# Recurrent convolution: both directions in one set of TensorE rows, the input's share precomputed in bf16 parts

**Profile.** How to read it: one execution, slowest core, us unless ns; L and a number is a source line. 1 busy time by engine, 2 the same in 40 slices (tenths; PEclk the granted TensorE clock), 3 DMA queues, 4 the chain that set the end, 5 groups by cost and what they waited for, 6 DMA issues and landing times. The chain is left out here.

```text
span 7509.6 us, 170080 instructions
## 1 busy us (share of the span) xinstructions
PE 6514.4 (87%) x51873; PEld 4016.2 (53%) x51873; DVE 6491.9 (86%) x4454; ACT 4633.2 (62%) x10041; POOL 2796.1 (37%) x2188
## 2 busy tenths in 40 slices
PE   8999999999666688888888888888888888888867
PEld 3564547876222455555555555555555555555535
DVE  7888878887333799999999999999999999999962
ACT  7888778887455455555555555555555565555541
POOL 5555445554222433333333333333333333333300
PEclk9999999999767899999999999999999999999985
DMA  6666666666566211111111111111111111111153
GB/s 144 155 154 155 149 151 155 154 154 148 183 219 224 57 28 28 27 27 28 27 29 27 27 27 28 27 28 27 27 28 27 27 27 27 28 27 28 27 168 111
DMA packets 919116, 589.56 MB, mean 79 GB/s; under 512 B 682445, under 2 KB 807277, under 8 KB 918381
## 3 DMA queue, kind: packets, MB, share of 16 engines
q1 hardware_dynamic: 918397, 581.03, 32.3%
HBM read 161.99 MB, written 146.15 MB: 41 GB/s over the span
## 5 line engine op out<-in xcount | busy, mean ns | idle before, releaser
L1040 DVE TENSOR_TENSOR_SCAN states<-decay,enter_ps 128x1024 f32<-128x1024 f32 x2048 | 4463.6, 2261 | 106.3 <-ACT enter_ps L946 101.5
L857 PE MATMUL enter_ps<-s_steps,s_tokens 128*128 128x128 bf16 (+1 forms) x16384 | 2132.5, 310 | 551.4 <-DVE states L1040 525.5
L857 PEld LDWEIGHTS enter_ps<-s_steps,s_tokens 128*128 128x128 bf16 (+1 forms) x16384 | 1589.3, 129 | 1672.5 <-DVE states L1040 1608.6
L931 ACT ACTIVATE decay<-rate_ps 128x504 f32<-128x504 f32 x4096 | 2196.5, 588 | 80.6 <-PE rate_ps L835 5.6
L997 POOL TENSOR_SCALAR s_wide<-s_rates,mask 128x512 bf16<-128x512 bf16 (+1 forms) x1088 | 1619.6, 1506 | 303.9 <-PE rate_ps L835 283.0
L835 PE MATMUL rate_ps<-s_wide,s_decays 128*128 128x256 bf16 x8192 | 1323.7, 284 | 22.3 <-POOL s_wide L997 21.6
L946 ACT COPY enter_ps<-states 128x16 f32<-128x16 f32 x1920 | 363.2, 189 | 1585.8 <-PE enter_ps L857 1585.8
L243 POOL TENSOR_TENSOR entered<-gates 128x512 f32<-128x512 f32 x512 | 900.3, 1758 | 888.3 <-ACT gates L203 888.3
L881 PE MATMUL y_ps<-states,spread 128*32 128x512 f32 x8320 | 1121.1, 611 | 23.0 <-issue 23.0
L1003 POOL COPY spread<-s_readout 128x64 f32<-128x64 f32 (+1 forms) x272 | 63.6, 234 | 2675.8 <-PE y_ps L881 2675.8
L161 PE MATMUL pre<-rows,weights_left 128*32 128x512 f32 x8192 | 911.0, 595 | 36.1 <-POOL rows L236 23.8
(11 more groups left out here) (150 smaller groups left out, 2563.4 us busy)
## 6 DMA issues: line engine op xcount, KB each, us to landing
rows<-feat SPq DMA_DIRECT2D x1024, 132.0 KB, 2.4
rows<-feat SPq DMA_DIRECT2D x512, 128.0 KB, 2.4
s_steps<-steps_dram SPq DMA_DIRECT2D x4096, 8.0 KB
rows<-feat SPq DMA_DIRECT2D x512, 127.8 KB, 2.4
tokens_dram<-tokens SPq DMA_DIRECT2D x32, 1024.0 KB, 5.9
s_rates<-rates_dram SPq DMA_DIRECT2D x256, 128.0 KB, 2.6
s_tokens<-tokens_dram SPq DMA_DIRECT2D x256, 128.0 KB
rates_dram<-parts SPq DMA_DIRECT2D x64, 384.0 KB, 4.0
```

Of the source, the lines that this page charges most:

```text
L857: mm = pe.matmul(out.rearrange("p h l -> p l h"), tokens[s][0:n * TERMS, k, :], steps[s][0:n * TERMS, k, 0:n, d:d + half], start=True, sto ...
L931: act.activation(decay[i][:, HEADS // 2 * h:HEADS // 2 * (h + 1), 1:], rate_ps[h][:, :, 0:n], ACT.Exp).then_inc(decay_ready, 1)
L1040: dve.tensor_tensor_scan(out, factor, term, 0.0, ALU.mult, ALU.add).then_inc(scanned, 1)
```

**Old kernel.**

| what | us |
|---|---|
| median of three runs | 7510.3 (7509.85 to 7513.89) |
| profiled execution, its own time | 7511.8 |
| its span | 7509.6 |
| first matmul of the recurrence starts | 23.75 |
| steps of the second round end, SP starts the last stores | 1858.2 |
| busy over the span: PE, DVE, ACT, POOL | 6514.4, 6491.9, 4633.2, 2796.1 |
| DMA share and rate between 200 and 1100 us | 0.68, 153 GB/s |

**Reference program.**

```python
hmap = jnp.einsum('bchw,oc->bohw', x, w_i2s)              # 4*32 channels, the same in every step
def s2s(hprev, w, b, wshift):
    hw = wshift(hprev); hd = shift_down_h(hw)
    return einsum(hd, w[:, :, 0]) + einsum(hw, w[:, :, 1]) + b
def step(lc, lh, rc, rh):                                 # 32 times
    o, f, i, g = split(sigmoid(s2s(lh, w_left, b_left, shift_right_w) + hmap))
    lc = f * lc + i * g;  lh = o * tanh(lc)
    ...                                                   # the same for rc, rh with w_right, shift_left_w
out_h = lh + shift_down_h(rh)
x1 = x + einsum(out_h, w_skip) + b_skip
```

**Patch.** The share of x and the biases are computed once per round: TensorE makes hmap, ScalarE and VectorE split it into three bf16 parts, and 96 DMAs per round copy them into `fields`, three parts in 96 partitions and ones for the biases in the rest. In each step, a bf16 matmul against an identity adds this share into PSUM. The state of left and right lies in one `rows` tile for each half of the images, left in partitions 0 to 63, right in 64 to 127, and the fp32 matmuls take 64 rows each, left and right in turn. A unit is now a half image of both directions. The sigmoids cover two gates in one instruction and need no bias. VectorE works on both directions of a unit in turn. The SP queue copies `feat` after each half image, so with half-length copies.

```diff
-                with sp.Fori(0, STEPS) as t:
-                    for s in range(STREAMS):
-                        sp.wait_ge(feat_ready, START + (r * STEPS + t) * SLOTS + CHUNKS * (s + 1))
-                        for q in range(GROUP):
-                            for part, (to, n) in ((0, above[side(s)]), (1, same[side(s)])):
-                                sp.dma_start(rows[s][32 * part:32 * part + 32, q, MARGIN + to:MARGIN + to + n],
-                                             feat[s][32 * q:32 * q + 32, 0:n]).then_inc(rows_in[s], DMA)
+                for i in range(IMAGES):
+                    sp.wait_ge(part3_ready, START + r * IMAGES + i + 1)
...
+                    for g in range(4):
+                        for p in range(FIELD_PARTS):
+                            sp.dma_start(fields[FEAT * p:FEAT * p + FEAT, i, g, :],
+                                         parts[i % 2][FEAT * g:FEAT * g + FEAT, p, :]).then_inc(fields_in[i % 2], DMA)
...
+                with sp.Fori(0, STEPS) as t:
+                    for h in range(2):
+                        for c in range(CHUNKS):
+                            p = CHUNKS * h + c
+                            if c == 0:
+                                sp.wait_ge(pre_ready, START + 4 * units_to(r, t, p + CHUNKS))
+                            for side in range(2):
+                                s = stream(side, h)
+                                sp.wait_ge(feat_ready, START + 2 * units_to(r, t, p) + side + 1)
+                                for q in range(GROUP):
+                                    for part, (to, n) in ((0, above[side]), (1, same[side])):
+                                        lo, hi = CIMG * c, min(CIMG * (c + 1), n)
+                                        at = CH * side + FEAT * part
+                                        sp.dma_start(rows[h][at:at + FEAT, q, MARGIN + to + lo:MARGIN + to + hi],
+                                                     feat[s][FEAT * q:FEAT * q + FEAT, lo:hi]).then_inc(rows_in[s], DMA)
...
-                            for g in range(4):
-                                for q in range(GROUP):
-                                    mm = pe.matmul(pre[c][32 * q:32 * q + 32, g, :],
-                                                   weights[side(s)][:, 32 * g:32 * g + 32],
-                                                   image(rows[s][:, q, :], MARGIN + CIMG * c),
-                                                   start=True, stop=True)
+                            for side in range(2):
+                                for k, g in enumerate(PAIR[j]):
+                                    for q in range(GROUP):
+                                        pe.matmul(pre[side][j][FEAT * q:FEAT * q + FEAT, k, :], field_w[side][:, g, :],
+                                                  fields[:, GROUP * h + q, g, BANK * c:BANK * c + BANK],
+                                                  start=True, stop=False)
...
+                            for k, g in enumerate(PAIR[j]):
+                                for q in range(GROUP):
+                                    for side in range(2):
+                                        mm = pe.matmul(pre[side][j][FEAT * q:FEAT * q + FEAT, k, :],
+                                                       weights[CH * side:CH * side + CH, FEAT * g:FEAT * g + FEAT],
+                                                       image(rows[h][CH * side:CH * side + CH, q, :], MARGIN + CIMG * c),
+                                                       start=False, stop=True)
...
-                for g in range(4):
-                    a = act.activation(gates[k % GATE_RING][:, g, :], pre[k % CHUNKS][:, g, :], ACT.Sigmoid,
-                                       bias=biases[side(k // CHUNKS)][:, g:g + 1])
+                first = PAIR[j][0]
+                act.activation(gates[ring(p, side)][:, first:first + 2, :], pre[side][j][:, :, :], ACT.Sigmoid
+                               ).then_inc(gates_ready, 1)
```

More of the change, by code:

```diff
@@ L27 @@
 START = 16
-OUT_RING = 4
+OUT_RING = 2
 GROUP = 4
@@ L41 @@
 CIMG = CROWS * PITCH
+X_RING = 4
+FIELD_PARTS = 3
 class Semaphores:
@@ L52, in __call__, with build_conv @@
         return self.made[-1]
+held = {}
 def conv_phase(nc, x_pad, w_left, w_right, bias_left, bias_right, w_skip_left, w_skip_right, b_skip, x1_dram):
+    held["conv"] = dict(x_pad=x_pad, w_left=w_left, w_right=w_right, bias_left=bias_left, bias_right=bias_right,
+                        w_skip_left=w_skip_left, w_skip_right=w_skip_right, b_skip=b_skip, x1_dram=x1_dram)
+def build_conv(nc, x_pad, w_left, w_right, bias_left, bias_right, w_skip_left, w_skip_right, b_skip, x1_dram, identity):
     with ExitStack() as ctx:
@@ L65, in conv_phase @@
         sem = Semaphores(nc, ctx, "conv")
-        rows = [sb(f"rows{s}", [128, GROUP, RW]) for s in range(STREAMS)]
+        IMAGES = 2 * GROUP
+        rows = [sb(f"rows{h}", [128, GROUP, RW]) for h in range(2)]
         feat = [sb(f"feat{s}", [128, IMG]) for s in range(STREAMS)]
@@ L69, in conv_phase @@
         gates = [sb(f"gates{i}", [128, 4, BANK]) for i in range(GATE_RING)]
[L70 to L74, removed]
+        squashed = [sb(f"squashed{i}", [128, BANK]) for i in range(2)]
@@ new lines, in build_conv @@
+        fields = sb("fields", [128, IMAGES, 4, LEN], BF16)
+        parts = [sb(f"field_parts{i}", [128, FIELD_PARTS, LEN], BF16) for i in range(2)]
+        x = [sb(f"x_{i}", [128, IMG]) for i in range(X_RING)]
+        x1 = [sb(f"x1_{i}", [128, BANK]) for i in range(OUT_RING)]
+        weights, x_weights = sb("weights", [128, 128]), sb("x_weights", [128, 128])
+        field_w = [sb("field_w_left", [128, 4, FEAT], BF16), sb("field_w_right", [128, 4, FEAT], BF16)]
+        eye = sb("eye", [FIELD_PARTS * FEAT, FEAT])
@@ L75, in conv_phase @@
+        bias, bias_rest = sb("bias", [1, 2, FEAT, 4]), sb("bias_rest", [1, 2, 4, FEAT])
+        bias_parts = sb("bias_parts", [1, FIELD_PARTS, 2, 4, FEAT], BF16)
         skip_w = [sb("skip_w_left", [128, CH]), sb("skip_w_right", [128, CH])]
         skip_b = sb("skip_b", [128, 1])
-        x1 = [sb(f"x1_{i}", [128, BANK]) for i in range(OUT_RING)]
-        pre = [ctx.enter_context(nc.psum_tensor(f"pre{c}", [128, 4, BANK], F32)) for c in range(CHUNKS)]
-        weights_in, zeroed, state_zeroed = sem("weights_in"), sem("zeroed"), sem("state_zeroed")
@@ L81, in conv_phase @@
-        x_in = [sem(f"x_in{s}") for s in range(STREAMS)]
+        pre = [[ctx.enter_context(nc.psum_tensor(f"pre{side}{j}", [128, 2, BANK], F32)) for j in range(2)]
+               for side in range(2)]
+        banks = [pre[i % 2][i // 2] for i in range(4)]
+        weights_in, bias_in, bias_step = sem("weights_in"), sem("bias_in"), sem("bias_step")
+        pool_zeroed, vector_zeroed = sem("pool_zeroed"), sem("vector_zeroed")
+        x_in = [sem(f"x_in{i}") for i in range(X_RING)]
+        fields_summed, part1_ready, rest_ready, part2_ready, part3_ready = (
+            sem("fields_summed"), sem("part1_ready"), sem("rest_ready"), sem("part2_ready"), sem("part3_ready"))
@@ L82, in conv_phase @@
+        fields_in = [sem(f"fields_in{i}") for i in range(2)]
         pre_ready, gates_ready, forgot_ready, entered_ready = (
@@ L90, in conv_phase, with flat, stream, ring @@
         block = ctx.enter_context(nc.Block())
[L93 to L100, removed]
+        UNITS = 2 * CHUNKS
+        SKIPS = IMAGES * CHUNKS
+        LOADS = 2 * IMAGES // X_RING
+        PAIR = ((2, 3), (0, 1))
+        above = [(PITCH + 1, IMG - PITCH - 1), (PITCH - 1, IMG - PITCH + 1)]
+        same = [(1, IMG), (-1, IMG)]
+        MOVES = 2 * GROUP * CHUNKS
+        FIELD_MOVES = 4 * FIELD_PARTS
         def image(tile, at):
             return tile[..., at:at + CIMG].rearrange("p (h w) -> p h w", w=PITCH)[:, :, 0:SIDE]
-        above = [(PITCH + 1, IMG - PITCH - 1), (PITCH - 1, IMG - PITCH + 1)]
-        same = [(1, IMG), (-1, IMG)]
-        MOVES = 2 * GROUP
+        def flat(tile):
+            return tile.rearrange("p c l -> p (c l)")
+        def stream(side, h):
+            return 2 * side + h
+        def ring(p, side):
+            return p % 2 * 2 + side
+        def units_to(r, t, p):
+            return (r * STEPS + t) * UNITS + p
         @block.sync
@@ new lines, in _ @@
+            for side, b in ((0, bias_left), (1, bias_right)):
+                sp.dma_start(bias[:, side, :, :], b[0:FEAT, :].rearrange("(o c) g -> o c g", o=1)).then_inc(bias_in, DMA)
+            for d, s in ((weights[0:CH, :], w_left[0:CH, :]), (weights[CH:128, :], w_right[0:CH, :]),
+                         (x_weights[CH:128, :], w_left[CH:128, :]), (skip_w[0][:, :], w_skip_left),
+                         (skip_w[1][CH:128, :], w_skip_right[0:CH, :]), (skip_w[1][0:CH, :], w_skip_right[CH:128, :]),
+                         (skip_b[CH:128, :], b_skip)):
+                sp.dma_start(d, s).then_inc(weights_in, DMA)
@@ new lines, in _, with load_x, set_bias_rows @@
```

(227 more changed lines are left out.)

57 lines of the change are left out of this document (7 added, 50 removed).

**Forecast.** The prediction took the SP queue's copy issues to bound the kernel: 256 * (10.16 - 6.88) = +840 us, plus some 65 us for copies of parts; 7,510 + 905 is about 8,400 us, between 7,950 and 8,530.

**Effect.** Slower: a run takes 13.6% more time than it did.

The changed kernel takes 8,532.6 us (median of four runs, 8,529.1 to 8,537.0) against 7,511.3 us before: ratio 1.136, 95% interval 1.134 to 1.138, so 1,021 us slower. The span of the profiled execution is 8,527.3 us, 1,017.7 us more than before.

The account below looks back on a forecast made before the run.

Parts of the forecast that it names:

- a new limit near 6 us on VectorE and GpSimd: Recurrence, engines alone: the change removes work, and after TensorE the next limit is VectorE and GpSimd near 6 us a unit.
- put at about 5 us a unit: TensorE in the recurrence: about 5 us a unit if 64-row tiles of left and right run side by side.
- the price hangs on the issue and not on the bytes: SP queue: small copies of 16 KB from SBUF take 0.64 us each, the cheapest, loads of 32 KB, 0.44.
- 10.16 us a unit instead of 6.88, +840 us: Recurrence: sixteen SP issues a unit at 0.635 us, which the next step's matmuls wait for; 256 units, +840 us.
- The 96 copies ahead of each round: Copies of parts before each round: 61 us a round at the same issue price, some 65 us over the present start-up.

**Why the prediction was wrong.**

The main cause of the slowdown is the number of DMA issues on the SP queue. Before, a unit (a half image of left and right) needed eight copies of the new state, and the queue was occupied for 5.1 of 6.9 us. The change cuts each copy in two. An issue of such a copy costs about 0.645 us, with 66 KB or with 8, sixteen take 10.3 us, and SP had no wait left between 200 and 1300 us, while TensorE stood 368 us of these waiting for copies. With the copies cut in two in the old kernel and nothing else changed, it took 8,369.5 us, 860 of the 1,021 us; with whole copies in the changed kernel 7,782.9 us; with the copies' bytes cut to an eighth and their number kept, 8,538.2 us.

The prediction named this cause and 8,400 us; the time is 8,532.6, just above the upper bound of 8,530. Point by point:

- That on the engines alone the change would gain on the 6.88 us a unit of before, with a new limit near 6 us on VectorE and GpSimd: borne out in size, 6.16 us a unit with three quarters of the copies left out. But there the turn runs through VectorE and ScalarE, which wait for each other, and TensorE, put at about 5 us a unit, needs 5.8 (busy for 656.3 of 700 us).
- That the price hangs on the issue and not on the bytes, read from 16 KB copies of a later stage at 0.64 us each: borne out. The first round takes 1,322 us with copies of 66 KB and with copies of 8 KB.
- 10.16 us a unit instead of 6.88, +840 us: measured +851.7 us, 10.32 us a unit instead of 6.99 over the steps of both rounds, at 0.645 us an issue instead of 0.635.
- The 96 copies ahead of each round, 61 us a round, "some 65 us over the present start-up": this is the term that failed, by 129 us. Measured +193.6 us: the first step starts at 119.8 us instead of 23.8, and the gap between the rounds is 137.1 us instead of 39.5.
- Two terms were not reckoned: +11.9 us in the last stores, -39.6 us in the later stages. All four together are, to rounding, the 1,017.7 us of the two spans. That the time came within 3 us of the bound is in part luck: the 39.6 us, whose cause is not known, hide a third of what the failed term is short.

The failed term took the work ahead of a round as 96 issues end to end, 61 us. Two things were left out. SP cannot issue the first copy of parts at once: in round 1 it does so at 45.3 us, and in round 2 62.6 us after the steps of round 1 have ended (1504.66 less 1442.06), behind the skip products, the stores of x and the loads of the next images. And from there it is a chain of 12.4 us an image, of which six precede the first step, 74.5 us a round. Both rounds together: 107.9 + 149.0 = 256.9 us, where the old kernel needed 63.3. The kernel after, SP's and ScalarE's timelines of the first and of two later ones of the eight images:

```profile
45.31 7.57 SPq L175 DMA_DIRECT2D fields<-field_parts  x12
...
95.45 7.48 SPq L175 DMA_DIRECT2D fields<-field_parts  x12
103.03 0.53 SPq L154 DMA_DIRECT2D x<-x_pad  x1
107.87 7.48 SPq L175 DMA_DIRECT2D fields<-field_parts  x12
```

```profile
104.37 1.01 ACT L302 CAST field_parts<-pre 128x1024 bf16<-128x1024 f32 x1 [10.46 <-DMA fields<-field_parts]
105.28 1.05 ACT L306 CAST field_parts<-gates 128x1024 bf16<-128x1024 f32 x1
```

```profile
26.92 13.71 DVE L367 MEMSET fields<- 32x16384 bf16 x1 [3.45 <-issue]
...
41.65 2.36 DVE L378 TENSOR_TENSOR gates<-pre,field_parts 128x1024 f32<-128x1024 f32 x2 [0.23 <-DVE field_w_right L371]
```

An image takes 12.4 us (107.87 less 95.45), of which SP issues for 8. ScalarE makes the next image's first part ahead of this image's second, and for it waits 10.46 us until the copies out of that buffer have landed; this image's copies start only behind that. The first image of round 1 also waits for VectorE, which until 40.6 us fills the ones rows of `fields`. The diff shows both orders and the memset; the prediction's sum had no wait in it. That another order would shorten this was not tried.

The Trainium skill says in "DMA: Bandwidth & Descriptors", section "Issuing engines are not separate DMA queues", that the time to start a DMA on the sequencer is usually small relative to the DMA itself. Here a copy of 66 KB lands 2.0 us after its issue and occupies SP for 0.645 us, a third as long; since sixteen follow each other on one queue while their landings overlap, this smaller part is what sets the pace.

**What to carry to other kernels.**

Count the DMA issues of each queue in one turn of a loop and multiply by the spacing that the trace shows between issues of that kind in a burst (0.645 us here): this is a floor for the turn, as hard as an engine's busy time, though the profile's page does not count it as busy. Cutting each transfer in two to start it earlier doubles this floor; joining transfers lengthens the chain through the step instead, as the changed kernel with whole copies shows (7.44 us a unit, where 6.16 remain with three quarters of the half copies left out), so both have to be reckoned. Work ahead of a loop that passes through several engines and a buffer ring costs its chain, here 12.4 us an image against 8 on the queue: look in the diff for a producer that waits for the buffer of the next item before it finishes this one.

**What the runs showed of the hardware that was not expected.**

In the steps of the changed kernel TensorE's granted clock falls where it idles. Two stretches: each engine's busy us and count, then the granted clock, DMA share and GB/s.

```profile
1008.00:1010.00 2.00, 1.86 (x24) 0.69 (x32) 0.00 (x0) 0.00 (x0) 0.00 (x0) 0.50 0.37 93
...
1014.00:1016.00 2.00, 2.00 (x40) 0.52 (x32) 0.96 (x2) 1.54 (x3) 1.85 (x2) 1.00 0.41 101
```

After 6.8 us without a matmul it is 0.50, the 1.2 GHz level, and 32 records of the fp32 matmuls take 3.67 us; later in the same burst it is 1.00, the 2.4 GHz level, and they take 1.95. The time of a round does not show it: the old kernel with halved copies is at 1.00 from 200 to 1300 us, where the changed kernel is at 0.83, and needs 1,321 us a round against 1,322.

The later stages, the same in all kernels, take 29 to 40 us less in all four kernels with the new first stage (5,573.1 to 5,584.0 us; before 5,612.7, and 5,617.2 in the old kernel with halved copies). The cause was not looked for.
